# First layer of a graph network: the first chunk's product by row tiles beside half of the input norm

### Which function is being tuned?

```python
x, src, dst                                     # (6250, 256), (100000,), (100000,)
xn = layernorm(x, axis=-1)
h = xn
for layer in range(6):
    agg = segment_sum(h[src], dst, num_segments=n)
    z = (h + agg) @ W1[layer] + b1[layer]
    z = relu(batchnorm(z, g1[layer], be1[layer])) @ W2[layer] + b2[layer]
    z = batchnorm(z, g2[layer], be2[layer])
    h = z if layer == 5 else relu(z)
x = x + h + mix(xn)
x = x + ffn(layernorm(x))                       # router and 8 experts
```

### What was edited?

The norm's statistics are kept for two units and one chain of small operations serves both, so there are four chains for eight units, and no window stands between their links. Only units 0 to 3 are normed before the first product; units 4 to 7 get their statistics, chains, application and subtraction as items of the first chunk's product. That product now goes by row tiles: for each row tile both feature halves and both pieces, so that the two halves fill two PSUM banks side by side and are complete together; the later chunks keep their order, half after half. The windows of the second chunk begin at step 50 of the first product and come every 1.35 steps (before: from step 0, every 1.9 steps). The slots of the gathered chunks begin at step 212 (before 112), the preparation of the first weights at step 198 (before 4), and the first chunk's second product at step 270 (before 206). The window banks stay four to pair 72 (before 48). The dense steps are read from a table that could cut a slab into blocks of columns; here each slab is one block.

```diff
-LINKS = 10
-
-FOUR_BANKS = 48
+FOUR_BANKS = 72
+BLOCKS = [[CWIN]] * NDC
 PASSES = [(0, 0, 0), (0, 0, 1), (1, 0, 0), (1, 0, 1), (0, 1, 0), (1, 1, 0)]
...
+def block_cols(t, b):
+    return WD * (BLOCKS[t][b - 1] if b else 0), WD * BLOCKS[t][b]
+
+
+def dense_steps(l, t):
+
+    if l == 0 and t == 0:
+        return [[(0, s // 2 % 2, s // 4, s % 2)] for s in range(STEPS)]
+    if l or len(BLOCKS[t]) == 1:
+        return [[(0, s // 98, s % 98 // 2, s % 2)] for s in range(STEPS)]
...
+DENSE = [[dense_steps(l, t) for t in range(NDC)] for l in range(2)]
+SELF_AT = {tb: n + 1 for n, tb in enumerate((t, b) for t in range(NDC) for b in range(len(BLOCKS[t])))}
+
+
+def half_done(t):
+    b = len(BLOCKS[t]) - 1
+    return [s for s, group_ in enumerate(DENSE[0][t]) if (b, 0, 48, 1) in group_][0]
+
+
+START = []
+for w_ in range(CWIN):
+    START.append(("window", w_))
+    START.extend({
+        9: [("slots", 0)], 11: [("low", 0), ("low", 1)], 13: [("bits", 1)], 15: [("bits", 2)], 19: [("slots", 1)],
+        21: [("stats", 3), ("chain", 1)], 25: [("apply", 2)], 29: [("slots", 2)], 37: [("apply", 3)],
+        49: [("low", 2)], 61: [("keys", 1), ("low", 3)], 65: [("bits", 3)], 75: [("keys", 2)], 91: [("keys", 3)],
+    }.get(w_, ()))
...
         for t in range(NDC - 1):
-            for i in range(CWIN):
-                add(STEPS * t + 1.9 * i, "window", CWIN * (t + 1) + i)
+            goal = CWIN * (t + 1) + BLOCKS[t + 1][0]
+            g, pitch = (50, 1.35) if t == 0 else (0, 190 / (goal - made))
+            for i in range(made, goal):
+                add(STEPS * t + g, "window", i)
+                c, j = divmod(i, CWIN)
+                if j + 1 in BLOCKS[c]:
+                    add(STEPS * t + min(g + 8, STEPS - 2), "self", c, BLOCKS[c].index(j + 1))
+                g += pitch
+            made = goal
+        add(0, "stats", 4)
+        add(0, "stats", 5)
+        add(0, "chain", 2)
+        add(48, "apply", 4)
+        add(54, "apply", 5)
+        add(76, "stats", 6)
+        add(76, "stats", 7)
+        add(76, "chain", 3)
+        add(94, "low", 4)
+        add(104, "low", 5)
+        add(106, "apply", 6)
+        add(118, "apply", 7)
+        add(150, "low", 6)
+        add(152, "low", 7)
         add(0, "bits", 4)
         add(2, "bits", 5)
         add(38, "keys", 4)
@@ -146,7 +205,7 @@
         add(106, "keys", 6)
         add(STEPS * (NDC - 1) + 60, "flag_sum")
         add(STEPS * (NDC - 1) + 130, "flag_end")
-        g0, g1 = 112, STEPS * NDC - 100
+        g0, g1 = 212, STEPS * NDC - 100
...
-        first = [(4 + (56 + 0.6 * g if j else 0), ("weights", 0, j)) for j, g in enumerate(W_STEPS)]
-        return first + [(STEPS + 50, ("norms",))] + prep(1, STEPS + 60, False) + prep(2, STEPS + 300, False)
+        first = [(STEPS + 2 + 0.35 * g, ("weights", 0, j)) for j, g in enumerate(W_STEPS)]
+        return first + [(STEPS + 110, ("norms",))] + prep(1, STEPS + 130, False) + prep(2, STEPS + 360, False)
...
+            if l == 0 and t == 1 and s == 0:
+                out.append(("zin", 0, 0))
+                out.append(("zin", 0, 1))
             if l == 0 and t > 0:
-                if s == 2:
+                if s == 2 and t > 1:
                     out.append(("zin", t - 1, 1))
-                if s in (10, 16, 22, 28):
-                    q = (s - 10) // 6
+                late = 74 if t == 1 else 10
+                if s in (late, late + 6, late + 12, late + 18):
+                    q = (s - late) // 6
                     out.append(("gemm1", t - 1, q))
                     half_open = q == 2
-            if l == 0 and s == 100:
+            if l == 0 and t and s == half_done(t) + 3:
...
-    def dve_ln_chain(u, fill):
-        a0, n, k = UNITS[u]
-        y, v, a, b = (lnt[0][:k, 0:n], lnt[1][:k, 0:n], lnt[2][:k, 0:n], lns[u % 2][:k, 1, 0:n])
-        if u >= 2:
-            dve.wait_ge(s_xu, u - 1)
-        dve.tensor_scalar(v, mvx[:k, 0:n, 1], 1e-5, None, ALU.add).then_inc(s_dv, 1)
-        fill()
-        dve.wait_ge(s_dv, dn())
-        dve_rsqrt(y, v, a, b, fill)
-        dve.tensor_scalar(lns[u % 2][:k, 0, 0:n], y, 768.0, None, ALU.mult)
-        dve.scalar_tensor_tensor(out=b, in0=mvx[:k, 0:n, 0], scalar=-768.0, in1=y, op0=ALU.mult,
+            dve.bn_aggr(m[:k, i, :], stx[:k, i, :])
+        dve.bn_aggr(m[:k, n - 1, :], stx[:k, n - 1, :]).then_inc(s_dv, 1)
+        dve.wait_ge(s_dv, dn())
+
+    def dve_ln_chain(g):
+
+        n = 14 if g < 3 else 8
+        y, v, a, b = (lnt[0][:, 0:n], lnt[1][:, 0:n], lnt[2][:, 0:n], lns[g % 2][:, 1, 0:n])
+        if g >= 2:
+            dve.wait_ge(s_xu, 2 * g - 2)
+        dve.tensor_scalar(v, mvx[:, 0:n, 1], 1e-5, None, ALU.add).then_inc(s_dv, 1)
+        dve.wait_ge(s_dv, dn())
+        dve_rsqrt(y, v, a, b)
+        dve.tensor_scalar(lns[g % 2][:, 0, 0:n], y, 768.0, None, ALU.mult)
+        dve.scalar_tensor_tensor(out=b, in0=mvx[:, 0:n, 0], scalar=-768.0, in1=y, op0=ALU.mult,
...
-        dve_ln_chain(0, lambda: None)
+        dve_ln_stats(1)
+        dve_ln_chain(0)
         dve.tensor_copy(ident8[:, :], ident, saturate=False)
         dve.tensor_copy(id16[:, :], ident).then_inc(s_id, 1)
-        dve_ln_stats(1)
         dve_first_keys()
-        windows = iter(range(CWIN + 8))
-        for u in range(1, 8):
-            if u > 1:
-                dve_ln_stats(u)
-            dve_ln_chain(u, lambda: dve_window(next(windows)))
-            if u <= 5:
-                dve_ln_low(u - 1)
-            if 3 <= u <= 5:
-                dve_key_bits(u - 2)
-        for w in windows:
+        dve_ln_stats(2)
+        for w in range(8):
             dve_window(w)
-        dve_slab_self(0)
-        for u in range(5, 8):
-            dve_ln_low(u)
+        for item in START:
+            kind, i = item
+            if kind == "window":
+                dve_window(i + 8)
+            elif kind == "stats":
+                dve_ln_stats(i)
+            elif kind == "chain":
+                dve_ln_chain(i)
+            elif kind == "low":
+                dve_ln_low(i)
+            elif kind == "bits":
+                dve_key_bits(i)
+        dve_slab_self(0, 0)
...
+        act_ln_apply(1)
+        for item in START:
+            kind, i = item
+            if kind == "window" and i % 2:
+                act_pair(i // 2)
+            elif kind == "apply":
+                act_ln_apply(i)
+            elif kind == "slots":
+                act_turned_slots(i)
+            elif kind == "keys":
+                act_turned_keys(i)
...
         pe_turn_keys(0)
-        for u in range(1, 8):
-            for w in range(LINKS * (u - 1), LINKS * u):
-                if w >= 8:
-                    pe_window(w - 8)
-            if u <= 3:
-                pe_turn_slots(u - 1)
-            if 4 <= u <= 6:
-                pe_turn_keys(u - 3)
-        for w in range(7 * LINKS, CWIN + 8):
-            pe_window(w - 8)
+        for item in START:
+            kind, i = item
+            if kind == "window":
+                pe_window(i)
+            elif kind == "slots":
+                pe_turn_slots(i)
+            elif kind == "keys":
+                pe_turn_keys(i)
...
-        for u in range(8):
-            a0, n, k = UNITS[u]
-            if u:
-                sp_low(u - 1)
-            sp.wait_ge(s_xu, u + 1)
-            sp.dma_start(urows(d_XN, u), xg[u % 4][:k, 0:n, :]).then_inc(s_xst[u % 4], 16)
-        sp_low(7)
-        sp_slab_store(0)
+        for u in range(0, 8, 2):
+            if u == 4:
+                sp_slab_store(0)
+            sp_normed(u)
+            sp_normed(u + 1)
+            sp_low(u)
+            sp_low(u + 1)
...
+                for b, half, a, q in DENSE[min(l, 1)][t][s]:
+                    k, r = rows(a), 2 * a + q
+                    c0, c1 = block_cols(t, b) if l == 0 else (0, width(t))
+                    if r == 0 and half == 0:
+                        if l == 0:
+                            pe.wait_ge(s_self, SELF_AT[t, b])
+                        else:
+                            n = NDC * l + t
+                            pe.wait_ge(s_slab[n % 2], 16 * ((n - NDC) // 2 + 1))
+                    if r == 0 and t and l:
+                        pe.wait_ge(s_gev, gemm_count(l, 0, t - 1, half))
+                    elif r == 0 and t and b == 0:
+                        pe.wait_ge(s_zlo[0], 2 * (t - 1) + half + 1)
+                    if r == 0 and t == 0 and l:
+                        pe.wait_ge(s_gev, gemm_count(l - 1, 1, NG2 - 1, half))
+                    if t == 0 and half == 0 and q == 0:
+                        if l == 0 and (a % 7 == 0 or a == 48):
+                            pe.wait_ge(s_lo, (a // 7 if a < 42 else 6 if a < 48 else 7) + 1)
+                        if l and a % 2 == 0:
+                            pe.wait_ge(s_hlo, NPAIR * (l - 1) + a // 2 + 1)
+                    v = slab_view(t, NDC * l + t).rearrange("p (a x) -> p a x", a=NT)
+                    c = D * q + P * half
```

(97 more changed lines are left out.)

### Where does the old version spend its time?

The page is one execution under the profiler, slowest core; times in us unless marked ns, Lnnn a source line. Parts: engine busy times, 40 slices in busy tenths (PEclk is TensorE's granted clock), DMA queues, the critical chain, the costliest instruction groups (busy, mean ns, idle before and its releaser), DMA issues.

```text
span 3777.0 us, 69343 instructions
## 1 busy us (share of the span) xinstructions
PE 3631.5 (96%) x26358; PEld 2032.8 (54%) x26358; DVE 2104.4 (56%) x6775; ACT 1418.3 (38%) x2665; POOL 2756.5 (73%) x2845
## 2 busy tenths in 40 slices
PE   2899999999999999999999999999999999999999
PEld 1455554644456555555556555555554556665666
DVE  9988775555465443732227222272223776777766
ACT  6666664200042000510006000060001767677777
POOL 5566664777767777667776777667776799999997
PEclk9999999999999999999999999999999999999999
DMA  6434342668525555255552565535554100000000
GB/s 206 146 125 150 125 152 85 206 221 272 178 99 189 192 177 173 87 186 193 197 179 96 168 210 179 166 135 193 190 177 126 56 22 12 23 12 23 11 16 10
DMA packets 203708, 506.20 MB, mean 134 GB/s; under 512 B 33860, under 2 KB 137872, under 8 KB 196848
## 3 DMA queue, kind: packets, MB, share of 16 engines
q0 software_dynamic: 83360, 227.95, 20.2%
q1 hardware_dynamic: 120016, 273.74, 20.1%
HBM read 412.08 MB, written 89.48 MB: 133 GB/s over the span
## 4 chain that ended last, share of the span: by engine, by line
PE 79%; DVE 9%; ACT 4%; issue 3%; DMA 2%; POOL 2%; SPq 0%; POOLq 0%; ACTq 0%; DVEq 0%
PE bank L1181 49%; PE bank L2428 6%; PE bank L2411 6%; PE bank L2396 5%; PE bank L1217 4%; PE bank L1293 3%; PE bank L983 2%; DMA sg<-pieces_d,ssrc 1%; ACT h L2467 1%; DVE zh L2167 1%; ACT f L2468 1%; DVE st L2192 1%; DVE ohk L782 1%; POOL ry L1406 1%; DVE ohl L781 1%
## 5 line engine op out<-in xcount | busy, mean ns | idle before, releaser
L1181 PE MATMUL bank<-slab,pieces 128*128 128x510 fp8e4 (+1 forms) x9408 | 2310.6, 378 | 5.1 <-DVE slab L801 5.1
L1518 POOL DMA_INDIRECT sg<-pieces_d,ssrc x1322 | 1257.6, 951 | 537.2 <-issue 246.3
L1181 PEld LDWEIGHTS bank<-slab,pieces 128*128 128x128 f16 (+1 forms) x9408 | 800.3, 97 | 672.1 <-DVE slab L801 7.5
L1899 DVE TENSOR_SCALAR so<-iota,skey 128x49 f16<-128x49 f16 (+21 forms) x1322 | 314.9, 259 | 606.7 <-PE bank L1217 603.9
L1423 ACT ACTIVATE z<-bank,prm,ct 128x510 f32<-128x510 f32 (+2 forms) x130 | 95.0, 750 | 1232.3 <-DVE st L1417 1232.3
L1217 PEld LDWEIGHTS bank<-so,sg 128*128 128x128 f16 x5288 | 322.3, 96 | 283.8 <-DMA sg<-pieces_d,ssrc 11.3
L1518 POOL DMA_INDIRECT sgm<-pieces_d,ssrc x400 | 382.6, 956 | 122.4 <-issue 82.5
L2686 POOL TENSOR_SCALAR btmp<-bob,rw 128x256 f32<-128x256 f32 (+1 forms) x343 | 400.5, 1168 | 33.5
L2467 ACT ACTIVATE h<-bank,fscale 128x512 f16<-128x512 f32 (+2 forms) x416 | 315.2, 758 | 185.9 <-PE bank L2411 185.7
L1217 PE MATMUL bank<-so,sg 128*128 128x51 f16 (+20 forms) x5288 | 343.1, 182 | 8.1 <-DMA sg<-pieces_d,ssrc 8.1
L930 ACT ACTIVATE slab<-bank 128x490 fp8e4<-128x490 f32 x408 | 278.6, 695 | 140.9 <-PE bank L983 137.1
(11 more groups left out here) (355 smaller groups left out, 3941.7 us busy)
## 6 DMA issues: line engine op xcount, KB each, us to landing
slab<-slabs SPq DMA_DIRECT2D x40, 3123.8 KB
pieces_d<-pieces SPq DMA_DIRECT2D x60, 512.0 KB
slabs<-slab SPq DMA_DIRECT2D x8, 3123.8 KB, 11.9
sg<-pieces_d,ssrc POOLq DMA_INDIRECT x1322
mx<-xnorm SPq DMA_DIRECT2D x24, 512.0 KB, 6.4
ws<-L_ffn_W_dram SPq DMA_DIRECT2D x32, 256.0 KB, 6.5
sgm<-pieces_d,ssrc POOLq DMA_INDIRECT x400
experts<-wp SPq DMA_DIRECT2D x24, 256.0 KB, 4.5
```

The costliest lines, as they stand in the source:

```text
L1181: ins = pe.matmul(psD[half][:, 0:w], PC[:k, a, c:c + P], v[:k, a, :], start=(r == 0), stop=(r == 97))
L1518: pool.indirect_dma_start(out=SG[j % ring_of(l)][:, :], out_offset=None, in_=d_H[:, :], in_offset=bass.IndirectOffsetOnAxis(ap=SI[:, j:j + ...
L1899: dve.tensor_scalar(SO[j % ring_of(l)][:, 0:w], iota[:, 0:w], SK[:, j:j + 1], None, ALU.is_equal).then_inc(s_soh, 1)
```

### How fast was the old version?

| | |
|---|---|
| median of 3 runs | 3783.66 us (3782.8 to 3784.66) |
| the profiled execution | 3781.01 us, span 3777.0 us |
| TensorE busy | 3631.5 us, 96% of the span |
| VectorE busy | 2104.4 us, 56% |
| ScalarE busy | 1418.3 us, 38% |
| GpSimd busy | 2756.5 us, 73% |
| share of TensorE in the chain that ended last | 79% |
| share of VectorE in that chain | 9% |

### What was expected?

VectorE was taken to set the pace until the first product at 111 us, TensorE from 200 us on. Second-stage start 176 - 160, less 2 (joint) and 3 (slots), gave 11 us earlier: 3773 us, range 3763 to 3783.

### Faster or slower?

The kernel needs nearly the same time, 0.11% more.

| | before | after |
|---|---|---|
| median | 3783.51 us (40 runs) | 3787.21 us (40 runs) |
| ratio to before, 95% interval | | 1.0011 (1.0006 to 1.0016) |
| profiled execution, span | 3781.01 us, 3777.0 us | 3783.36 us, 3779.4 us |
| first product begins | 111.27 us | 93.00 us |
| second slab stored | 177.58 us | 170.75 us |

The kernel is slower, by about 4 us. The start did what was forecast: 18.3 us were won there. The first product stage lost 11.4 us (up to the second slab), the second stage another 11.9, together 23.3. From the third slab to the end the two kernels differ by 2.6 us. (A slab counts as stored when its store is issued, which is when it is whole.)

A forecast was written before the change was run, and what follows sets the result against it.

The forecast's parts named there:

- The product starts near 93 us: Before the first product: about 18 us of norm work leaves VectorE, so it starts near 93 us instead of 111.27.
- The second stage can start near 157 to 162 us: End of the first product stage: with VectorE needing about 64 us, the second starts near 157 to 162 us against 176.
- the terms as written, 17 and 45: VectorE in the first product stage: about 17 us for norms and 45 us more for windows, given as about 64 us.
- the 2 us joint: Start of the second stage: both halves end together, so it waits about 2 us for the copy to SBUF.
- TensorE's own term: First product stage: 196 steps and 102 windows, two steps and a window taking 0.54 us, so some 53 us.
- 3 us for the slots: Second stage: about 16 slots at 0.10 us with their self term, 3 us, move behind its start.
- Carried to the end: After the first stages: nearly all that follows is TensorE's, so the net 11 us won should last to the end.
- The named way to the other side: First stage: norms in in-order queues stop windows and product, stretching it by all the start gave up; 3789 us; slower 0.13.
- the net of 11 us: Whole change: 176 - 160 - 2 - 3 = 11 us earlier, carried to the end.
- The prediction's 0.48 us a window: First product stage: VectorE's cost per window, roughly 0.48 us, taken from the VectorE-bound stretch after 111 us.

### Why was the prediction wrong?

**Main cause of the measured outcome.** 18.3 us were won before the first product, and 23.3 us were lost in the two stages behind it. The larger part of the loss, 14.1 us, was two waits that came from places in the order and not from the amount of work: items whose place in the common order no longer fits their producers. With the key bits moved alone the first stage fell from 79.0 to 71.4 us, with the weights' load moved alone the second from 73.9 to 67.4 us (7.6 and 6.5 us). With VectorE's split of the fifth key tile put ahead of the norm statistics and the first weights' load put ahead of the slab's store, and nothing else altered, the kernel took 3772.0 us where the changed kernel stands at about 3786.5 and the kernel before at 3782.3. The rest of the loss, about 9 us, is described below; no run took it away.

**"The product starts near 93 us" was right.** It began at 93.00 us against 111.27. What left VectorE (statistics of four units 8 us, six chains 9 us, one subtraction 2 us) had been given as 18 us, though these terms add to 19; the time gained was 18.3. VectorE was busy 86.1 us up to this point against 101.0 before, so 14.9 us were work and the rest fewer idle stretches; the terms were not tested one by one.

**"The second stage can start near 157 to 162 us" was the step that failed, by 10 us.** It began at 172.04. I had priced this stage by the work in it, 64 us of VectorE's (the terms as written, 17 and 45, add to 62) against 53 us of TensorE's, with only the 2 us joint at its end as a wait. VectorE's busy time was near that, 65.9 us; but the stage lasted 79.0 us, and TensorE stood in 17.5 us of it. That was priced at nothing, although the diff put statistics, chain, key bits and key transpose of one producer chain at fixed places. VectorE splits the key bits, GpSimd turns them into keys in about 8 us (101.75 to 110.0), TensorE transposes them at step 38. Before, TensorE came to that step 12.5 us after the product began (windows between the steps), the bits 4.2 us after it, and it waited 1.23 us. After, it came there in 10.7 us, since no window stands in the first 50 steps, and the bits came only after 8.2 us, behind the statistics: it waited 6.36 us. In that time VectorE stood 8.06 us as well. With the bits moved ahead, the second stage began at 165.0 us. The 3 to 8 us that are left against the forecast lie beside waits for ScalarE's copies (4.55 and 2.52 us), which stand in its queue behind the application of the norm (5.2 us for a unit); no run took these away, so their share is not shown. TensorE's own term was too small as well: it was busy 61.5 us in the stage, not 53, some of it at the lower clock (mean granted clock of the stage 0.94).

**The clock came with the holes.** Behind the 6.36 us hole TensorE ran 12 matmuls of 510 columns in 4.88 us, 0.41 us each, the 1.2 GHz level; without the hole they took 2.75 us, at the 2.4 GHz level. That is 2.1 us on top of the hole. The granted clock was 0.50 from 110 to 113 us, 0.69 to 116 us and 1.00 from there. The Trainium skill, "TensorE: Matmul & The Clock Gate", Part 1, says that the throttled clock is the default and that activity lifts it; the trace agrees: the clock was at half behind the idle 6.36 us and was full again once TensorE had worked. Moving the bits did not save this cost but moved it: the kernel with both repairs has a granted clock of 0.50 from 118 to 121 us, behind a wait of 4.55 us, where the changed kernel ran at 1.00. With the bits moved alone the stage became 7.6 us shorter, and the sum of its waits 7.4 us.

**The moved weights were priced at nothing, and that was wrong.** The prediction counted 2 us for the joint and 3 us for the slots that were pushed into the second stage. The joint cost 0.96 us, and the kernel before had waited 1.16 us at the same place. But the preparation of the first weights had moved there too, with 10 steps between the load and its first use. The load is issued 0.46 us after the store of a 3.1 MB slab on the same queue. VectorE waited 8.49 us for it, TensorE stood 4.93 us for windows and found the lower clock after that (granted 0.50 from 186 to 189 us). The kernel before had the load behind a slab's store as well, and it took 12.4 us to land; but its first use came 21 us after the issue, so nobody waited. A load of the same size without a slab's store just ahead landed in 3.1 us. The Trainium skill, "DMA: Bandwidth & Descriptors", Queues, rings and completion order, says that on each DMA engine a queue's descriptors are consumed in ring order; the trace agrees with 12.4 and 11.6 against 3.1 us. No run tells this from a plain sharing of the DMA engines with the store, and none gave the load another queue. With the load issued before the store the stage from second to third slab took 67.4 us against 73.9; before the change it took 62.0. The 5.4 us that stay are near what was forecast for joint and slots together (5 us), but in part by luck: 2.4 us of TensorE's idle time in that stage is a wait for the prepared first weights, which the forecast did not have.

**"Carried to the end" was right, to within some 5 us.** From the third slab to the end of the span the kernel before took 3537.4 us, the changed one 3534.8, the one with both repairs 3535.7, those with one repair 3538.5 (bits) and 3539.5 (load).

**The named way to the other side** (norms in the in-order queues stop windows and product, the first stage stretches by all that the start gave up, 3789 us) came near in its total, 3787.2 us, and true in part in its mechanism. The stage stretched by 12.7 us and not by 18. TensorE stood 10.2 us of it behind ScalarE's applications and VectorE's statistics, chain and subtraction, as that rival said; the single largest wait, 6.36 us, was the keys' placement, which it did not name. The links themselves were cheap: the chain of small operations, which now has nothing between its links, took 2.3 us from 98.91 to 101.17 us.

**So the net of 11 us** was a price for the change with its items in the right places: with both repairs the kernel was 10.3 us below the kernel before. As written, the change lost 14.5 us to two placements. That 10.3 is so near 11 is partly luck, since terms inside the sum erred both ways: the start of the second stage by 3 us or more, the joint by 2.

### What carries over to other kernels?

When work is pulled ahead or put off in an order that all engines follow, check every item that keeps its step number: the time at which each engine reaches that step has changed, and its producer may now stand behind the moved work. Follow each cross-engine chain (who makes it, who stands for it, when it is really needed) with durations from the trace; sums of busy time per stage do not show such a wait. For a load, the same check includes what stands ahead of it on its queue: ten steps were no lead for 256 KB behind 3.1 MB. And an in-order engine that is given a long item (5.2 us of ScalarE's for a unit of the norm) holds up the short ones behind it that another engine waits for: 3.41 and 2.53 us here.

### What did the runs show of the hardware?

A wait of TensorE can cost more than its length when the clock falls in it: 6.36 us of hole and 2.1 us more for the next 12 matmuls; with the 4.93 us hole at 186 us the mean granted clock of 170 to 200 us was 0.89, without it 1.00. Not every wait did so: behind 3.41 us at 123 us the clock stayed at 1.00. The recorded clock alone can mislead: from 93 to 96 us the changed kernel ran 8 matmuls in 3 us at a recorded 1.00, where the kernel with the bits moved ran 6 in 2.4 us, about the same pace, at a recorded 0.50; the durations tell the level.

A window costs VectorE more while GpSimd works. Its two one-hots last 0.28 and 0.24 us in the rows when VectorE is alone, and windows then follow each other every 0.36 us, less than the sum of the two durations, which overlap. Beside GpSimd's key work (busy 6.4 of 7.0 us from 115.5 us on), windows came every 0.59 us, with nothing recorded that VectorE waited for, and single one-hots lasted up to 0.84 us. The prediction's 0.48 us a window lies between the two. No run separates this from other work going on at that time.

```profile
116.91 0.80 DVE L845 TENSOR_SCALAR ohk<-iota,keys 128x245 f16<-128x245 f16 x1
...
134.34 0.28 DVE L845 TENSOR_SCALAR ohk<-iota,keys 128x245 f16<-128x245 f16 x1
```
